# One subtraction per adjacency block in the aggregate stage: VectorE takes all 2048 columns, GpSimd none

**Trace summary.** How to read it: one execution, slowest core, us unless ns; L and a number is a source line. 1 busy time by engine, 2 the same in 40 slices (tenths; PEclk the granted TensorE clock), 3 DMA queues, 4 the chain that set the end, 5 groups by cost and what they waited for, 6 DMA issues and landing times. The chain is left out here.

```text
span 1375.4 us, 38412 instructions
## 1 busy us (share of the span) xinstructions
PE 1026.3 (75%) x14777; PEld 947.5 (69%) x14777; DVE 1055.3 (77%) x2146; ACT 771.1 (56%) x1390; POOL 511.3 (37%) x485
## 2 busy tenths in 40 slices
PE   4388899999999999312699904989888121899992
PEld 4388899999999999301588803878777010688882
DVE  6488887788756777576788869799897766788885
ACT  3576676667877766122466608657664222566651
POOL 3430000000000000367766615846544476666600
PEclk9999999999999999655799956999999555899996
DMA  6366657778898776032232245889781123222114
GB/s 264 119 234 262 260 196 254 266 286 293 311 385 310 284 288 249 32 103 83 85 93 76 60 129 244 346 320 350 298 324 72 53 95 105 85 82 78 48 32 153
DMA packets 76227, 261.50 MB, mean 190 GB/s; under 512 B 11566, under 2 KB 21852, under 8 KB 55464
## 3 DMA queue, kind: packets, MB, share of 16 engines
q1 hardware_dynamic: 49448, 206.20, 41.5%
q10 hardware_dynamic: 17536, 36.21, 7.2%
q0 software_dynamic: 9088, 16.94, 3.6%
HBM read 204.06 MB, written 57.07 MB: 190 GB/s over the span
## 5 line engine op out<-in xcount | busy, mean ns | idle before, releaser
L493 PE MATMUL banks<-rowops,m 128*128 128x130 f16 (+1 forms) x8192 | 477.2, 220 | 43.2 <-DVE m L591 42.4
L493 PEld LDWEIGHTS banks<-rowops,m 128*128 128x128 fp8e4 x8192 | 474.5, 98 | 46.0 <-issue 32.1
L408 ACT ACTIVATE pos<-f1g,col_steep 128x512 fp8e4<-128x512 f32 x512 | 322.0, 711 | 76.3 <-DVE m L585 76.3
L1708 PE MATMUL agg<-ry,ah 128*128 128x258 f16 x1024 | 180.4, 281 | 32.1 <-DVE al L1647 11.0
L1708 PE MATMUL agg<-ry,al 128*128 128x129 f16 x1024 | 179.1, 224 | 0.0
L1608 ACT ACTIVATE ah<-adjg 128x2048 f16<-128x2048 f32 x64 | 122.2, 1916 | 68.4 <-PE agg L1708 68.4
L1647 DVE TENSOR_TENSOR al<-adjg,ah 128x1536 f16<-128x1536 f32 x64 | 136.3, 2175 | 20.1 <-ACT ah L1608 19.3
L1588 POOL TENSOR_TENSOR al<-adjg,ah 128x512 f16<-128x512 f32 x64 | 118.1, 1856 | 79.7 <-ACT ah L1608 79.7
L1708 PEld LDWEIGHTS agg<-ry,ah 128*128 128x128 f16 x1024 | 102.5, 100 | 50.6 <-DVE al L1647 18.6
L1254 ACT ACTIVATE h32b<-banksb,b1b 128x256 f32<-128x256 f32 x220 | 92.1, 470 | 58.1 <-PE banksb L1352 57.8
L365 POOL TENSOR_TENSOR vd<-xf,col_wd 128x512 f32<-128x512 f32 x16 | 20.8, 1300 | 257.8 <-DVE xf L639 208.3
(11 more groups left out here) (348 smaller groups left out, 1866.3 us busy)
## 6 DMA issues: line engine op xcount, KB each, us to landing
adj<-in_adj SPq DMA_DIRECT2D x96, 1024.0 KB, 5.6
adjg<-in_adj SPq DMA_DIRECT2D x64, 1024.0 KB, 6.0
x_rows<-pad ACTq DMA_DIRECT2D x8, 4420.0 KB, 22.6
xga<-x_rows SPq DMA_DIRECT2D x39, 130.0 KB, 2.2
xgb<-x_rows SPq DMA_DIRECT2D x39, 130.0 KB, 2.2
wfb<-in_L_ffn_W SPq DMA_DIRECT2D x18, 256.0 KB, 3.1
f1g<-f_row SPq DMA_DIRECT2D x16, 256.0 KB, 6.3
wfa<-in_L_ffn_W SPq DMA_DIRECT2D x16, 256.0 KB, 3.5
```

The lines of the kernel that those rows point to most:

```text
L408: ins = nc.scalar.activation(pos[:, n % 2, i, :], f1g[:, kg % 2, :], ACT.Sigmoid, bias=steep[:, jt:jt + 1], scale=STEEP, saturate=False)
L493: mm = nc.tensor.matmul(banks[:, kg % 2, t, o * w:(o + 1) * w], m[:, n % RING, j, t * P:(t + 1) * P], operand(k, q, j, o, h), start=first, ...
L1708: mm = nc.tensor.matmul(bank[t][:, 0:W if part else 2 * W], (ah, al)[part][:, q % RING, jt % CJ, t * P:(t + 1) * P], ry[:, jt, 0, :] if pa ...
```

**Timings so far.**

| what | value |
|---|---|
| time, median of 3 runs | 1377.39 us (1376.07 to 1378.45) |
| the profiled execution: its time, its span | 1377.28 us, 1375.4 us |
| busy, share of the span: TensorE, VectorE, ScalarE, GpSimd | 75%, 77%, 56%, 37% |
| mean granted TensorE clock | 0.884 of full speed |
| matmuls of the aggregate stage (L1708) | 858.5 us to about 1061 us of the span |
| ScalarE, a high part (L1608), 64 of them | 1916 ns each |
| VectorE, a low part of 1536 columns (L1647), 64 of them | 2175 ns each |
| GpSimd, a low part of 512 columns (L1588), 64 of them | 1856 ns each |

**Computes.**

```python
def _L1_gnn_ref(x, adj, kernel, bias, beta):
    scale = jnp.reciprocal(jnp.sum(adj, axis=1) + beta)
    agg = adj @ x + beta[:, None] * x
    return scale[:, None] * agg @ kernel + bias

x = x + _L1_gnn_ref(_layernorm(x, axis=-1), adj, L1_gnn_kernel, L1_gnn_bias, L1_gnn_beta)
```

**Patch.** The low part of a block becomes one VectorE instruction over all 2048 columns. GpSimd's loop over the blocks, its semaphore and the two waits on that semaphore (by TensorE and by the queue that reloads `adjg`) are gone.

```diff
-    CV = CJ - 1
...
-        s_al, s_alp = sem("adj_lo_by_vector"), sem("adj_lo_by_gpsimd")
+        s_al = sem("adj_lo")
...
                         sp.wait_ge(s_al, n + 1)
-                        sp.wait_ge(s_alp, n + 1)
                         sp.dma_start(adj[:, q, :, :], io["adj"][bass.ds(n, 1)].squeeze(0)).then_inc(s_adj[q], 16)
...
             def _(pool):
-                pool.sem_inc(s_alp, NQ)
...
-                with pool.Fori(0, NG) as g:
-                    for q in range(NQ):
-                        pool.wait_ge(s_ah, g * NQ + (q + 1))
-                        nc.gpsimd.tensor_tensor(al[:, q % RING, CV:CJ], adj[:, q, CV:CJ], ah[:, q % RING, CV:CJ],
-                                                ALU.subtract).then_inc(s_alp, 1)
...
                         dve.wait_ge(s_ah, g * NQ + (q + 1))
-                        nc.vector.tensor_tensor(al[:, q % RING, 0:CV], adj[:, q, 0:CV], ah[:, q % RING, 0:CV], ALU.subtract).then_inc(s_al, 1)
+                        nc.vector.tensor_tensor(al[:, q % RING], adj[:, q], ah[:, q % RING], ALU.subtract).then_inc(s_al, 1)
...
                             pe.wait_ge(s_al, g * NQ + (q + 1 + NQ))
-                            pe.wait_ge(s_alp, g * NQ + (q + 1 + NQ))
```

**Effect.** Run time went down by 1.5%.

| | before | after |
|---|---|---|
| time, median of 4 runs | 1377.92 us (1376.07 to 1379.75) | 1356.19 us (1354.56 to 1357.14) |
| ratio, 95% interval | | 0.9846 (0.983 to 0.9862) |
| the profiled execution: its time, its span | 1377.28, 1375.4 us | 1356.36, 1354.6 us |
| mean granted TensorE clock | 0.884 | 0.890 |

The kernel is 21.7 us faster. The profiled spans differ by 20.8 us, and 20.70 us of that is there when the aggregate stage's last sums are copied (1061.05 us before, 1040.35 after).

What follows compares the result with a forecast made beforehand. TensorE was taken to pace the aggregate stage except where VectorE's low parts come late. Returning 17 us of stalls plus 3 at the start gave 20 us of 1377.39: predicted 1358 us, range 1353 to 1367.

Steps and rivals of the forecast that it cites:

- The loss in stalled groups: Aggregate stage: seven groups take 178.87 us, against 161.91 at 23.13 each; 16.96 us lost to VectorE stalls, up to 17 returned.
- The cost of 2048 columns: VectorE's low part: at about 1.03 ns a column, 2048 columns take an estimated 2.27 us, against 1.74 for 1536.
- That the slow instructions would go with GpSimd: VectorE without GpSimd: slow cases expected to go, low part's worst 2.82 us against 1.74 at best; group's finish 4.43 us.
- The margin at the fourth block: After the copies: VectorE owes 6.7 us, three prepared blocks give TensorE over 8; no stall, about one or two us spare.
- The start: Aggregate stage's first block: VectorE alone has the low part by 855.1 us, some 3 us earlier than TensorE's first matmul, 858.5.
- The way to the other side: If VectorE's 2048 columns take 2.7 us or more alone, every group stalls, about 1397 us; slower given 0.05.

**Why the prediction was right.**

**The main cause.** GpSimd's subtraction slowed VectorE's by more than the 512 columns it took over were worth. Where blocks followed each other without a pause, VectorE's 1536 columns took 2.40 us from start to start beside GpSimd's subtraction (2.72 us the longest single one after the first group); alone, 2048 columns take 2.21. The finish of a group took up to 7.56 us instead of 4.81. So VectorE was late at every second group boundary and kept TensorE waiting 11.0 us in three waits of 3.7 us, and after each of them TensorE's granted clock fell to the lower level for a while (one block took 5.3 us at 0.50 instead of 2.69). Shown from three sides: with GpSimd's subtraction cut to 8 columns and every wait kept, the kernel before took 1359.2 us instead of 1376.9; with its subtraction put back beside the changed kernel, nobody waiting for it, 1408.0 instead of 1356.2; with a memset there that reads nothing, 1354.8.

**The loss in stalled groups.** In the kernel before, groups of about 23.1 us and stalled groups of 28.5 to 29.6 alternated. The prediction took the first of the short groups, 23.13 us, as what every group would take, and put what was above it, 17.0 us over seven groups, down to VectorE. That was right, and a little small: the seven periods fell by 18.57 us, to 22.90 each, since even the short groups of before lost 0.1 to 0.2 us.

**The cost of 2048 columns.** Estimated at 2.27 us from the slope between 516 and 1536 columns; measured 2273 ns at least, 2284 in the median. The instructions overlap a little, 2.21 us from start to start, so VectorE is busy 22.03 us a group where the prediction had 22.6.

**That the slow instructions would go with GpSimd.** This was an expectation, not yet shown by the trace of before, and it carried the whole gain. It held: from the second group on none of VectorE's low parts takes more than 2293 ns, and those up to 3.36 us come in the first, which still meets GpSimd's bias additions.

**The margin at the fourth block.** After the copies VectorE must finish the group and make the fourth block's low part before TensorE has used up three prepared blocks. The prediction gave VectorE 6.7 us for it and saw one or two us to spare; it is nearer 0.7. In the changed kernel VectorE's finish begins 1.5 us behind the copies, a delay that the prediction left out, and takes 4.81 us, not the 4.43 of the last group. TensorE starts a group at 881.40 us and is through three blocks by about 881.40 + 3 x 2.69 = 889.5; VectorE begins the fourth low part at 886.52 and is done about 888.8. The sum needed only that it be positive, but the changed kernel is nearer to a stall in every group than the prediction said.

**The start.** Said to save some 3 us. Before, GpSimd's share of the first block waited behind its bias additions: from VectorE's first low part to the first matmul it was 6.7 us and is 3.4. The stage itself began 0.9 us later in the profiled execution of the changed kernel, so the terms are 18.57 + 2.99 - 0.86 = 20.70 us at the last copy (2.99 us being what the first group saves from VectorE's first low part to the copies). Predicted 1358 us with a sum of 20; measured 1356.19.

**The way to the other side.** The prediction named stalls in every group as the way to a slower kernel, at about 1397 us, if 2048 columns took 2.7 us or more even alone. Alone they do not. But the mechanism is real: with the subtraction put back beside the changed kernel VectorE needed 2.82 us a block in a stretch of eight, all seven periods were 28.8 us or more, and the time was 1408 us, 11 above that price.

**What to carry to other kernels.**

Before giving a share of a two-input VectorE operation to GpSimd, compare VectorE's own start-to-start time with and without the helper: here 1536 columns with help took 2.40 us back to back, 2048 without took 2.21. Look at the spread of one instruction's duration (1740 to 2821 ns) rather than its mean or median; a second, slower value that appears in unrelated lines of the same engine, such as 0.69 and 1.65 us for one sum, says that something beside it is in the way. And look at the pattern over groups: when short and long groups alternate, the short group is a first estimate of the pace without stalls (here 23.13 us, and 22.90 after), and the long group's excess of what can be won.

**What the runs showed of the hardware.**

- Two subtractions, each with two inputs in SBUF, on VectorE and GpSimd do not share: the later one waits out the earlier one. In the kernel with GpSimd's subtraction cut to 8 columns these took 0.2 us or 1.77, the latter ending with VectorE's instruction; with the full subtraction put back beside the changed kernel VectorE's 2048 columns took 2.27 us or up to 3.36, that is 1.09 more, about the 1.15 that GpSimd's subtraction lasts. The Trainium skill states this on the page "SBUF — State Buffer": in "SBUF: two separate sides" that VectorE and GpSimd hold a common port pair as an exclusive lock for a whole instruction, and in "Who interferes with whom" that a VectorE instruction with two SBUF inputs contends with a GpSimd instruction that reads SBUF, not with one that only writes it. The traces agree on both: with a GpSimd memset of 1378 ns for every block in the subtraction's place, VectorE's low parts took 15.50 us for seven, as without it.
- Such waiting is shown as busy time. In the kernel with 8 columns GpSimd's median instruction is 1772 ns long, though it does 0.2 us of work; and the changed kernel's VectorE, with a third more columns to subtract, is busy 1049.2 us over the span against 1055.3 before.
- TensorE's clock after a stall, in the kernel before: after a wait of 3.7 us a granted clock of 0.50 (1.2 GHz) over 5.3 us; after the other two waits, as long, first 0.9 and 0.5 us at 1.00, then 0.50 over 3.4 and 3.3 us. After the waits of 1.4 us for the copies it stayed at 1.00 in every group of the changed kernel.
